# Attention loop: PE gives scores and bias chunks one step in advance

**Profiler page.** The page is one execution under the profiler, slowest core; times in us unless marked ns, Lnnn a source line. Parts: engine busy times, 40 slices in busy tenths (PEclk is TensorE's granted clock), DMA queues, the critical chain, the costliest instruction groups (busy, mean ns, idle before and its releaser), DMA issues. The chain is left out here.

```text
span 1762.1 us, 51947 instructions
## 1 busy us (share of the span) xinstructions
PE 1433.9 (81%) x17336; PEld 1100.7 (62%) x17336; DVE 1195.0 (68%) x3140; ACT 920.9 (52%) x1750; POOL 991.1 (56%) x1092
## 2 busy tenths in 40 slices
PE   5000344489999999999999999999999989597996
PEld 3000131167878788777888787778788767473566
DVE  1699965367777777777777777677777767364543
ACT  0000254157777777676777777676777634222330
POOL 7746222046677766776676766667676668401220
PEclk9999855579999999999999999999999999655777
DMA  2100068989899999999998989899999831210006
GB/s 50 36 1 1 6 155 287 362 286 324 274 323 288 331 286 311 290 295 301 291 324 275 330 271 329 270 307 296 300 308 305 286 87 31 48 49 8 1 0 188
DMA packets 269451, 374.88 MB, mean 213 GB/s; under 512 B 28316, under 2 KB 213668, under 8 KB 264542
## 3 DMA queue, kind: packets, MB, share of 16 engines
q1 hardware_dynamic: 267234, 371.19, 65.5%
q0 software_dynamic: 2048, 1.18, 0.5%
HBM read 175.00 MB, written 197.22 MB: 211 GB/s over the span
## 5 line engine op out<-in xcount | busy, mean ns | idle before, releaser
L1017 POOL TENSOR_TENSOR X<-X,mx 128x512 f32<-128x512 f32 x768 | 794.8, 1041 | 423.3 <-DVE mx L1146 422.9
L1078 ACT ACTIVATE UK<-UP 128x512 f32<-128x512 f32 (+1 forms) x688 | 375.4, 546 | 299.0 <-PE UP L1169 297.1
L1084 ACT ACTIVATE PT<-TU 128x512 f32<-128x512 f32 x768 | 457.9, 596 | 65.8 <-PE TU L1206 62.6
L1206 PE MATMUL TU<-ident,X 128*128 128x128 f32 x3072 | 467.0, 274 | 2.9 <-POOL X L1017 1.6
L1206 PEld LDWEIGHTS TU<-ident,X 128*128 128x128 f32 x3072 | 379.5, 141 | 48.7 <-POOL X L1017 10.4
L1108 DVE TENSOR_TENSOR XQ<-BI,XQ 128x512 f32<-128x512 f32 x480 | 331.9, 691 | 79.4 <-PE BI L1181 41.7
L1146 DVE CUSTOM_DVE_ANT_1 X<-SC,XQ 128x512 f32<-128x512 f32 x384 | 262.6, 685 | 134.4 <-PE SC L1197 123.0
L1146 DVE CUSTOM_DVE_ANT_0 X<-SC,XQ 128x512 f32<-128x512 f32 x384 | 260.4, 684 | 97.9 <-PE SC L1197 94.0
L1181 PE MATMUL BI<-FX,TT 96*128 96x64 bf16 (+1 forms) x4608 | 302.0, 220 | 29.3 <-DVE XQ L1108 25.9
L1197 PE MATMUL SC<-FX,gB 96*128 96x256 bf16 (+2 forms) x1536 | 303.8, 279 | 12.1 <-DMA gB<-gD_scratch 8.4
L1181 PEld LDWEIGHTS BI<-FX,TT 96*128 96x128 bf16 x4608 | 239.4, 107 | 94.8 <-DVE XQ L1108 72.2
(11 more groups left out here) (227 smaller groups left out, 1153.0 us busy)
## 6 DMA issues: line engine op xcount, KB each, us to landing
ubD_scratch<-UK SPq DMA_DIRECT2D x192, 512.0 KB, 6.0
ubD_scratch<-UK SPq DMA_DIRECT2D x192, 384.0 KB, 6.2
XQ<-ubD_scratch SPq DMA_DIRECT2D x192, 384.0 KB, 6.3
XQ<-ubD_scratch SPq DMA_DIRECT2D x192, 256.0 KB, 5.0
gB<-gD_scratch SPq DMA_DIRECT2D x96, 192.0 KB
gB<-gD_scratch SPq DMA_DIRECT2D x96, 128.0 KB
gD_scratch<-gparts SPq DMA_DIRECT2D x48, 192.0 KB, 2.9
gB<-gD_scratch SPq DMA_DIRECT2D x96, 64.0 KB
```

Of the source, the lines that this page charges most:

```text
L1017: pool.tensor_tensor(X[:, s % XR, :], X[:, s % XR, :], mx[:, s % XR:s % XR + 1].to_broadcast([P, S]), ALU.subtract).then_inc(s_sh, 1)
L1078: act.activation(UK[:, v // UG % UR, v % UG, cols], UP[:, cols], ACT.Copy).then_inc(s_uc, 1)
L1084: act.activation(PT[:, u % PR, :], TU[:, u % TB_, :], ACT.Exp, scale=SCALE).then_inc(s_ex, 1)
L1206: mm = pe.transpose(TU[:, u % TB_, jb * P:(jb + 1) * P], X[:, u % XR, jb * P:(jb + 1) * P], ident[:])
```

**Old kernel.**

| | before |
|---|---|
| median of 3 runs | 1752.8 us (1746.8 to 1757.9) |
| profiled execution, its own time | 1763.68 us |
| its span | 1762.1 us |
| PE busy | 1433.9 us, 81% |
| VectorE (DVE) busy | 1195.0 us, 68% |
| GpSimd (POOL) busy | 991.1 us, 56% |
| ScalarE (ACT) busy | 920.9 us, 52% |
| mean share of the DMA engines, 600 to 800 us | 0.94 |

**Reference program.**

```python
q = shape_heads(x @ Wq + bq)
k = shape_heads(x @ Wk + bk)
v = shape_heads(x @ Wv + bv)
pos_k = (rel_table @ Wpk + bpk)[ids].reshape(Sx, Sx, H, D)
pos_q = (rel_table @ Wpq + bpq)[ids].reshape(Sx, Sx, H, D)
scores = jnp.einsum('bhid,bhjd->bhij', q, k)
scores = scores + jnp.einsum('bhid,ijhd->bhij', q, pos_k)
scores = scores + jnp.einsum('ijhd,bhjd->bhij', pos_q, k)
scores = scores / math.sqrt(D * 3.0)
attn = jax.nn.softmax(scores, axis=-1)
out = jnp.einsum('bhij,bhjd->bhid', attn, v)
```

**Modification.** In PE's list alone, scores are given a step ahead, the first before the loop. The chunk of the next step is given in this one, so that the chunk that stood in the step behind a sum with P now stands in front of that sum. The other engines' lists and all buffers stay.

```diff
             def step(at):
                 for h, s in at:
-                    if s < UH:
-                        score(h, s)
+                    if s + 1 < UH:
+                        score(h, s + 1)
+                    elif s + 1 == UH and not last_head(h):
+                        score(h + 1, 0)
                 for h, s in at:
                     if key_unit(h, s):
                         hk, v = key_unit(h, s)
@@
                     if TURN <= s < UH + TURN:
                         turn(h, s - TURN)
                 for h, s in at:
-                    if chunk_at(h, s):
-                        pair, c, n = chunk_at(h, s)
+                    if chunk_at(h, s + 1):
+                        pair, c, n = chunk_at(h, s + 1)
                         if pair == 0 and c == 0:
                             pe.wait_ge(s_tc, h + 2)
                         bias(n, pair, c)
@@
                     if (s - OUT + 1) % 4 == 0 and 0 <= q < UH // 4:
                         sum_values(h, q)
 
+            score(0, 0)
             heads(pe, step, unrolled=True)
```

**After the run.** Slower: a run takes 2.4% more time than it did.

The change made the kernel slower: 1787.0 us (1783.1 to 1807.4, 4 runs) against 1755.35 us (1746.8 to 1765.5, 4 runs), a ratio of 1.0244 with a 95% interval from 1.0193 to 1.0295.

The account below looks back on a forecast made before the run. The prediction took TensorE (PE), busy 198.66 of 200 us, as the limit in the attention loop. From 1752.8 us it took 10 for fewer chunk waits and added 4 for gB waits: 1747 us, range 1728 to 1766.

Parts of the forecast that it names:

- PE seldom waits for what hangs on it: Attention loop: VectorE's sum still waits for the turn four steps back to free its X buffer, at little cost to PE.
- The gain: Chunks through bank BI: one wait in three goes, 160 waits of 0.06 us, 10 us saved.
- free step: Step whose chunk waits for nothing: 0.50 us from turn to chunk, against 0.56 us where PE waits for BI.
- Early scores: Scores given a step earlier in the attention loop: worth nothing by themselves, since VectorE's waits for scores cost nothing.
- 4 us to the tables: PE's waits for gB, 7.5 us in 1,000 us, grow by 4 us over the whole loop.
- The way to slower: gB and key bias loads come no earlier; each of 47 table changes costs 0.7 us, 1786 us; over 1% slower 0.13.

**Why the prediction was wrong.**

The prediction was 1747 us with a range of 1728 to 1766; the kernel took 1787.0 us.

A few words first. In a step TensorE (PE) gives, in this order, the scores, a key bias unit, the turn (transpose) of the tile X of three steps back, and in most steps a chunk of query bias into the one bank BI; every fourth step it sums the values with P, the exponentials. VectorE's list has, for each step, a sum (scores and bias into one of four X buffers) and behind it the add of the step's chunk from BI into the table XQ. The loop is the attention loop, from its first score to its last, and a group is four of its steps.

**The step that failed.** The prediction saw that VectorE's sum of a step's scores could not start before PE had turned the X tile of the step four back, and judged that "PE seldom waits for what hangs on it". It forgot that the add of the chunk stands behind that sum in VectorE's list, and that the next chunk waits for the add through the single bank BI. Before, the sum was released by the score at the start of PE's step and ran while PE did the turn and the chunk; only the add, 0.69 us, stood between two chunks. With the chunk a step ahead, the turn that frees the X tile comes directly in front of the chunk's matmuls. The sum then starts inside them (834.46 us, the matmuls from 834.12 to 834.74) and pushes the add to 835.07 and the next chunk to 835.82. The step takes 1.70 us instead of 1.41, the four around it 6.30 instead of 6.04. In the loop PE stood idle in front of BI 37.6 us in 161 places, against 2.4 us in 4 before, and the loop went from 1141.9 to 1184.3 us, 42.4 more. This wait is the main cause, and it was shown from two sides. With a fifth X buffer, which lets the sum wait for a turn one step older, the changed kernel had groups of 6.00 us and a loop of 1147.1 us; the buffer alone, in the kernel before, shortened the loop by only 5.9 us. With the add put ahead of the sum in VectorE's list and four buffers, the same groups took 6.01 us, though the loop, 1163.7 us, kept 21.8 us of loss: PE then waited in 800 us 12.3 us for the gB tables (5.4 before) and 6.2 us for the score banks (none before). VectorE was 143 us busy in 200 us and still on PE's path: its order counted, not its load. The Trainium skill, in "PSUM — Partial Sum Buffer", section "Engine vs sequencer instructions", says that VectorE's queue is strictly first in, first out; the trace agrees, with the chunk in BI ready at 834.74 us and its add starting only at 835.07, 0.61 us behind the start of the sum.

**The gain, mis-sized and given back.** The prediction said that two waits of each three chunks become one, each worth 0.06 us. The number of waits was right where the buffer was there (161 in the loop, for 160). The size was too small. The prediction took its free step at the first chunk of a half head, where turn and chunk start 0.50 us apart; in the free steps further on it is 0.44 (829.34 to 829.78), against 0.56 where PE waits. So a waiting step took 1.41 us and a free one 1.28 in the second half of a head, 0.13 more, and 1.41 and 1.33 in the first, 0.08 more. It was given back all the same, because the step that has neither a chunk nor a sum with P is now 0.83 to 0.89 us short, and its key bias matmul waits for ScalarE's copy of the last unit, a term that the prediction did not have. With the fifth buffer four steps took 6.00 us against 6.04 in the second half of a head, and 6.27 against 6.14 in the first, where ScalarE's copy takes 0.60 us and not 0.49. In the same kernel PE's weight loads waited for that copy 41.6 us in 800 us, against 15.8 us before. The kernel as changed had the same wait, 39.3 us, so it is a second and smaller part of the loss.

**Early scores were held to be worth nothing, and cost something.** With the scores alone a step ahead and the chunks back in their own step, the loop took 26.7 us more, at unchanged 6.04 us for four steps. PE waited for the tables gB 14.7 us in 800 us against 5.4, and 9.2 us for VectorE to free a score bank, against none. VectorE still had to wait for chunks in order, 1.2 us at a time (165.7 us in 140 places, against 29.7 in 124 before), so it could not use the early scores, while a score bank and a gB table are needed a step sooner. This is a reading of the waits: a fifth X buffer did not remove them (12.9 and 8.5 us), and a fourth score bank was not tried. The prediction gave 4 us to the tables and nothing to the score banks.

**The way to slower had the right time and the wrong reason.** It gave 1786 us if each change of the gB table cost more. In the kernel after, PE's wait for gB was 4.2 us in 1,000 us, less than the 7.5 before: PE, held at the bank BI, seems no longer to have come early to the tables. These waits came up only where the one for BI was gone: 10.4 us in 800 us with the fifth buffer, against 3.0 without it.

**What the measured times left out.** The loop lost 42.4 us and the profiled execution 26, since the unchanged stages behind the loop took 238.7 instead of 256.3 us, at a higher granted clock (0.84 against 0.53 in 50 us of them). Why the clock rose earlier there was not tried.

**What to carry to other kernels.**

Before moving an engine's work ahead, follow each thing that it feeds to the engine that takes it, and write down that engine's list in order: an instruction waits not only for its own input but for all that its predecessors wait for. Then check what frees each buffer in that chain; the release that was early by a full step may now come right in front of the work. And when the scores go ahead but the consumer can't follow, the lead is spent as lost room. More buffers took most of the loss away here (37.2 of 42.4 us), but no kernel with the change was faster than the one before.

**What the runs showed of the hardware.**

The stages behind the loop have the same instructions in each of these kernels, and took from 238.7 to 256.6 us by the clock that was granted. Before, PE was busy 48.13 of 50 us, from 1600 to 1650 us, at a mean granted clock of 0.53, close to the 1.2 GHz level; after, busy 47.96 of 50 us at the same place behind the loop, it was granted 0.84, mostly the 2.4 GHz level, with 267 matmuls instead of 186. In both PE had been busy only 64 of the 94 us ahead of it. The Trainium skill, "TensorE: Matmul & The Clock Gate", section "What's actually happening", has the clock throttled at rest and released by activity. The trace agrees that there are two levels. But from 1625.8 to 1645.8 us of the kernel before PE was busy all 20.00 us, as the profile counts it, at a granted clock of 0.50, so a full busy row did not tell here at which level it ran.

The mean granted clock of a whole execution goes with the length of those stages: in the four traces at 0.904 to 0.906 (the kernel before, with four and with five X buffers, the changed kernel with five, and the one with the add first) they took 254.9 to 256.6 us, in the two at 0.910 and 0.912 (the scores alone ahead, with four and five X buffers) 244.3 us, and in the one at 0.917 (the changed kernel) 238.7 us. So it does with the time: with the fifth buffer in the kernel before, executions at 0.917 to 0.919 took 1730.7 to 1740.6 us, and two at 0.905 and 0.906 took 1753.9 and 1752.6. So two executions of one kernel can differ by more than many changes make, and the length of the loop in the trace is the better measure of a change inside it.
